# Last conditioned feed-forward as a chain over eight groups with a late output normalisation, and a new order in the last experts

### What does this kernel compute?

```python
# xattn of layer 3, x_text = layernorm(X), y comes from the long convolution
scale_out, shift_out = jnp.split(c_t @ W_film_out + b_film_out, 2, axis=-1)
y = y * (1.0 + mod_gate * scale_out) + mod_gate * shift_out
xt = x_text + y
h = layernorm(xt, g_ffn, b_ffn)
h = jax.nn.gelu(h @ W1 + b1, approximate=False) @ W2 + b2
xt = xt + h
return layernorm(xt, g_norm_out, b_norm_out)        # X += tanh(gate) * this
...
# ffn of layer 3: 8 experts, top 2, 320 rows each
y_fb = jax.nn.gelu(xf @ fw1 + fb1, approximate=False) @ fw2 + fb2
...
    h = jax.nn.gelu(xf[idx] @ W1[e] + b1[e], approximate=False)
    y_e = h @ W2[e] + b2[e]
    y = y.at[idx].add(y_e * (w_e[idx] * valid)[:, None])
```

### What does the change do?

In `film_feed_forward` the hardware loops are gone and the work is a chain over eight groups. The normalised X is made by ScalarE from the scale and shift kept by the attention stage (`rs3`, `nm3`) into a ring of four, so the third set of statistics is not computed. TensorE writes the scales of four blocks at once without the bias row, and VectorE adds the bias and modulates a whole group in four operations, two groups ahead of the feed-forward. The bias b2 is added by GpSimd to a copy of the group and not by a matmul. The output's statistics stay on VectorE, its application goes to ScalarE (two groups late, between two Gelus) and gain, bias and the update of X to GpSimd. In `capacity_experts` eight more fallback units stand ahead of the list, two instead of one go after each of its steps, and a gather is issued ahead of the scatter that it followed.

```diff
-def film_feed_forward(nc, C, x3, y, tg):
+def film_feed_forward(nc, C, x3, y, spare, rs0, nm0, tg):
...
+        st, xb = (spare[:, RING * TOK * j:RING * TOK * (j + 1)].rearrange("p (r k d) -> p r k d", r=RING, k=GRP) for j in range(2))
...
+            def enter(g):
+                pool.wait_ge(xt_ready, g + 1)
+                pool.wait_ge(y_read, done(g - RING))
+                if g >= RING:
+                    pool.wait_ge(out_ready, g - RING + 1)
+                nc.gpsimd.tensor_tensor(xb[:, g % RING, :, :], st[:, g % RING, :, :], over_group(C.rows["L3_b2"]),
+                                        ALU.add).then_inc(xb_ready, 1)
+                NF.root(nc, pool, C, g // 2, g % 2)
+            def leave(g):
+                pool.wait_ge(out_ready, g + 1)
+                v = o[:, g % 2, :, :]
+                nc.gpsimd.tensor_tensor(v, v, over_group(rows[:, 0, :]), ALU.mult).then_inc(shaped, 1)
+                pool.wait_ge(shaped, 2 * g + 1)
+                nc.gpsimd.tensor_tensor(v, v, over_group(rows[:, 1, :]), ALU.add).then_inc(shaped, 1)
+                pool.wait_ge(shaped, 2 * g + 2)
+                nc.gpsimd.tensor_tensor(Xg[:, g, :, :], Xg[:, g, :, :], v, ALU.add).then_inc(left, 1)
+            enter(0)
+            enter(1)
+            for g in range(GROUPS + 2):
+                if g + 2 < GROUPS:
+                    enter(g + 2)
+                if g >= 2:
+                    leave(g - 2)
+                if g < GROUPS:
+                    NO.root(nc, pool, C, g // 2, g % 2)
+            pool.wait_ge(left, GROUPS)
...
-            def modulate(i, u):
-                for k in range(GRP):
-                    b = GRP * u + k
-                    v.wait_ge(film_done, done(BODY * i + b))
-                    nc.vector.tensor_tensor(y2[:, b % 2, :], yt[:, bass.ds(i, 1), b, :], fb[:, b % 2, 0:P],
-                                            ALU.mult).then_inc(vec.done, vec.one())
-                    nc.vector.wait_ge(vec.done, vec.count)
-                    nc.vector.tensor_tensor(y2[:, b % 2, :], y2[:, b % 2, :], fb[:, b % 2, P:2 * P], ALU.add).then_inc(
-                        film_read, 1)
-                    v.wait_ge(film_read, done(BODY * i + b))
-                    nc.vector.tensor_tensor(F.st[:, u, k, :], F.st[:, u, k, :], y2[:, b % 2, :], ALU.add).then_inc(
-                        vec.done, vec.one())
-                nc.vector.wait_ge(vec.done, vec.count)
...
-            def leave(i, u):
-                v.wait_ge(hn_ready, done(2 * i + u))
-                v.wait_ge(closed, done(2 * i + u))
-                nc.vector.tensor_tensor(F.st[:, u, :, :], F.st[:, u, :, :],
-                                        Y[:, u, :].rearrange("p (k d) -> p k d", k=GRP), ALU.add).then_inc(y_read, 1)
-                v.wait_ge(y_read, done(2 * i + u))
-                nc.vector.memset(C.carrier[:, :], 0.0)
...
-                x = C.Xt[:, bass.ds(i, 1), GRP * u:GRP * u + GRP, :].rearrange("p o k d -> p (o k d)")
-                nc.vector.scalar_tensor_tensor(out=x, in0=F.st[:, u, :, :].rearrange("p k d -> p (k d)"), scalar=tg,
-                                               in1=x, op0=ALU.mult, op1=ALU.add).then_inc(vec.done, vec.one())
-                nc.vector.wait_ge(vec.done, vec.count)
...
+            def enter(g):
+                v.wait_ge(film_done, done(g))
+                nc.vector.tensor_tensor(scales[:, :, :, :].rearrange("p k j d -> p k (j d)"),
+                                        fb[:, :, :, :].rearrange("p k j d -> p k (j d)"),
+                                        C.rows["L3_film"][:, 2 * P:4 * P].unsqueeze(1).to_broadcast([P, GRP, 2 * P]),
+                                        ALU.add).then_inc(film_read, 1)
+                v.wait_ge(film_read, done(g))
+                then(nc.vector.tensor_tensor(y2[:, :, :], yg[:, g, :, :], scales[:, :, 0, :], ALU.mult))
+                then(nc.vector.tensor_tensor(y2[:, :, :], y2[:, :, :], scales[:, :, 1, :], ALU.add))
+                v.wait_ge(st_ready, g + 1)
+                x = st[:, g % RING, :, :]
+                nc.vector.tensor_tensor(x, x, y2[:, :, :], ALU.add).then_inc(xt_ready, 1)
+                v.wait_ge(xt_ready, g + 1)
+                NF.statistics(nc, vec, lambda k: st[:, g % RING, k, :], g % 2)
+            def normalise(g):
+                NF.affine(nc, v, vec, g // 2, g % 2)
+                v.wait_ge(turned, done(g - 2))
...
+                    ins = NF.apply(nc, hn[:, g % 2, k, :], st[:, g % RING, k, :], g % 2, k)
...
+            def leave(g):
+                v.wait_ge(xb_ready, done(g))
+                v.wait_ge(closed, done(g))
+                x = xb[:, g % RING, :, :]
+                then(nc.vector.tensor_tensor(x, x, Y[:, g % 2, :].rearrange("p (k d) -> p k d", k=GRP), ALU.add))
+                NO.statistics(nc, vec, lambda k: xb[:, g % RING, k, :], g % 2)
+            def judge(g):
+                if g >= 2:
+                    v.wait_ge(out_ready, g - 1)
+                NO.affine(nc, v, vec, g // 2, g % 2)
+                v.sem_inc(judged, 1)
+            for g in range(2):
+                enter(g)
+                normalise(g)
+            for g in range(GROUPS):
+                if g + 2 < GROUPS:
+                    enter(g + 2)
+                if g >= 1:
+                    judge(g - 1)
+                leave(g)
+                v.sem_inc(y_read, 1)
+                if g + 2 < GROUPS:
+                    normalise(g + 2)
+                if g % 2:
+                    v.wait_ge(vec.done, vec.count)
+                    v.sem_clear(vec.done)
+                    vec.restart()
+            judge(GROUPS - 1)
...
+            def rows_in(g):
+                if g >= RING:
+                    act.wait_ge(hn_ready, done(g - RING))
+                    act.wait_ge(xb_ready, done(g - RING))
+                for k in range(GRP):
+                    b = GRP * g + k
+                    ins = nc.scalar.activation(st[:, g % RING, k, :], Xg[:, g, k, :], ACT.Identity, scale=rs0[:, b:b + 1],
+                                               bias=nm0[:, b:b + 1])
+                ins.then_inc(st_ready, 1)
+            def rows_out(g):
+                act.wait_ge(judged, g + 1)
+                if g >= 2:
+                    act.wait_ge(left, g - 1)
+                for k in range(GRP):
+                    ins = nc.scalar.activation(o[:, g % 2, k, :], xb[:, g % RING, k, :], ACT.Identity,
+                                               scale=NO.rs[:, g % 2, k:k + 1], bias=NO.nm[:, g % 2, k:k + 1])
+                ins.then_inc(out_ready, 1)
+            def take(g):
+                act.wait_ge(opened, done(NC * (g - 2) + NC - 1))
+                act.wait_ge(turned, done(g))
+                nc.scalar.activation(hT[:, g % 2, :], tr[:, :], ACT.Identity, scale=x3["g_ffn"],
+                                     bias=x3["b_ffn"]).then_inc(hT_ready, 1)
+            for g in range(3):
+                rows_in(g)
+            take(0)
+            for g in range(GROUPS):
+                for c in range(NC):
+                    n = NC * g + c
+                    act.wait_ge(closed, done(g - 2))
+                    act.wait_ge(opened, done(n))
+                    nc.scalar.activation(aT[:, g % 2, c, :], U[:, n % 2, :], ACT.Gelu,
+                                         bias=x3["b1"][:, c:c + 1]).then_inc(a_ready, 1)
+                    if c == 1 and g >= 2:
+                        rows_out(g - 2)
+                if g + 1 < GROUPS:
+                    take(g + 1)
+                if g + 3 < GROUPS:
+                    rows_in(g + 3)
+            rows_out(GROUPS - 2)
+            rows_out(GROUPS - 1)
...
+            def film(g):
+                pe.wait_ge(ct_in[g % 2], 16 * (g // 2) + 16)
+                pe.wait_ge(film_read, done(g - 1))
                 for k in range(GRP):
+                    out = fb[:, k, :, :].rearrange("p j d -> p (j d)")
+                    ins = nc.tensor.matmul(out, ctT[:, g % 2, k * P:(k + 1) * P], x3["film"][:, 2 * P:4 * P], start=True,
+                                           stop=True)
+                ins.then_inc(film_done, 1)
+            def turn(g):
+                pe.wait_ge(hT_ready, done(g - 1))
+                pe.wait_ge(hn_ready, done(g))
                 for k in range(GRP):
+                    ins = nc.tensor.transpose(tr[:, k * P:(k + 1) * P], hn[:, g % 2, k, :], C.ident)
                 ins.then_inc(turned, 1)
+            film(0)
+            film(1)
+            turn(0)
+            for g in range(GROUPS):
+                pe.wait_ge(hT_ready, done(g))
                 for c in range(NC):
+                    n = NC * g + c
                     pe.wait_ge(a_ready, done(n - 2))
+                    nc.tensor.matmul(U[:, n % 2, :], x3["W1"][:, c * P:(c + 1) * P], hT[:, g % 2, :], start=True,
+                                     stop=True).then_inc(opened, 1)
+                if g + 2 < GROUPS:
+                    film(g + 2)
```

(125 more changed lines are left out.)

1 line of the change is left out of this document (removed).

### What did one profiled run look like?

How to read it: one execution, slowest core, us unless ns; L and a number is a source line. 1 busy time by engine, 2 the same in 40 slices (tenths; PEclk the granted TensorE clock), 3 DMA queues, 4 the chain that set the end, 5 groups by cost and what they waited for, 6 DMA issues and landing times. The chain is left out here.

```text
span 2752.8 us, 49027 instructions
## 1 busy us (share of the span) xinstructions
PE 2266.6 (82%) x16715; PEld 1640.9 (60%) x16715; DVE 1736.0 (63%) x5433; ACT 1173.1 (43%) x2335; POOL 971.3 (35%) x1236
## 2 busy tenths in 40 slices
PE   6989765994899889977999999799688878776774
PEld 4656545994566656645887888565344446443553
DVE  5878642444899878745665666575888832556642
ACT  3555313662565532213554555465455531111231
POOL 1111164332666548731333333100566530111132
PEclk9999787997899999977999999899577755667687
DMA  7000511114000000010000000000000022000212
GB/s 247 8 8 4 79 42 47 47 47 164 7 7 6 2 1 1 1 25 15 5 9 5 5 5 3 1 1 7 6 15 14 9 70 73 12 8 0 62 51 109
DMA packets 67312, 84.35 MB, mean 31 GB/s; under 512 B 9306, under 2 KB 54972, under 8 KB 66084
## 3 DMA queue, kind: packets, MB, share of 16 engines
q1 hardware_dynamic: 61480, 70.79, 8.7%
q0 software_dynamic: 5632, 10.94, 1.3%
HBM read 55.61 MB, written 26.79 MB: 30 GB/s over the span
## 5 line engine op out<-in xcount | busy, mean ns | idle before, releaser
L1638 POOL TENSOR_TENSOR L_pr<-L_pr,L_rc 128x992 f32<-128x992 f32 (+1 forms) x128 | 130.7, 1042 | 315.2 <-DVE L_rc L1692 315.2
L600 PEld LDWEIGHTS L_T<-sec_const,L_pr 128*128 128x128 f32 x1024 | 116.9, 147 | 98.4 <-issue 64.9
L1677 DVE TENSOR_REDUCE L_mx<-L_S 128x8 f32<-128x992 f32 (+1 forms) x128 | 82.4, 685 | 147.4 <-PE L_S L1838 147.4
L517 ACT ACTIVATE L_pT<-L_T 128x512 f32<-128x512 f32 x256 | 146.2, 602 | 67.7 <-PE L_T L600 65.3
L527 ACT ACTIVATE L_pr<-L_pr 128x1024 f32<-128x1024 f32 x128 | 136.7, 1068 | 86.2 <-DVE L_pr L436 80.9
L600 PE MATMUL L_T<-sec_const,L_pr 128*128 128x128 f32 x1024 | 159.1, 292 | 2.7 <-ACT L_pT L517 0.6
L590 PE MATMUL L_S<-L_kx,L_qk 32*128 32x512 f32 x512 | 151.0, 683 | 8.6 <-issue 4.0
L358 POOL TENSOR_TENSOR L_pr<-L_pr,L_mx 128x1024 f32<-128x1024 f32 x64 | 121.4, 1896 | 92.2 <-DVE L_mx L432 92.2
L612 PE MATMUL L_O<-L_pT,L_V 128*32 128x128 f32 x2048 | 143.0, 285 | 0.0
L616 PE MATMUL L_O<-L_pT,L_units 128*32 128x128 f32 x2048 | 142.9, 285 | 0.0
L1215 DVE TENSOR_TENSOR L0f_hT<-L0f_sg,L0f_U 128x512 f32<-128x512 f32 x72 | 49.5, 688 | 140.3 <-ACT L0f_sg L1289 140.3
(11 more groups left out here) (586 smaller groups left out, 6358.6 us busy)
## 6 DMA issues: line engine op xcount, KB each, us to landing
conv_Tz<-kpad SPq DMA_DIRECT2D x8, 1024.0 KB, 5.6
sec_f<-in_sec_f SPq DMA_DIRECT2D x1, 6692.0 KB, 20.7
L_ctxT<-in_ctxT SPq DMA_DIRECT2D x32, 192.0 KB, 2.6
tile_in<-L0f_blank SPq DMA_DIRECT2D x1, 5200.0 KB, 31.7
L0f_xg<-tile_in SPq DMA_DIRECT2D x80, 65.0 KB, 1.8
sec_f<-in_sec_f SPq DMA_DIRECT2D x1, 4630.0 KB, 14.4
xnT<-tile_out SPq DMA_DIRECT2D x8, 512.0 KB, 6.9
xn<-tile_out SPq DMA_DIRECT2D x8, 512.0 KB, 7.6
```

Of the source, the lines that this page charges most:

```text
L517: nc.scalar.activation(pT[:, m % 2, 4 * half:4 * half + 4, :], T[:, slot(i, key, last), :].rearrange("p (j t) -> p j t", j=4), ACT.Identit ...
L600: ins = nc.tensor.transpose(T[:, slot(i, ("t", m, half), last), j * P:(j + 1) * P], pr[:, m % 4, 4 * p + h, :], C.ident)
L1638: ins = nc.gpsimd.tensor_tensor(pr[:, s % 4, :, cols], pr[:, s % 4, :, cols], rc[:, s % 2, j, :].unsqueeze(2).to_broadcast([P, 8, w]), ALU ...
```

### What were the times without the change?

| | us |
|---|---|
| time, median of 3 runs (range) | 2748.39 (2745.46 to 2763.57) |
| the profiled execution, its time | 2754.53 |
| its span | 2752.8 |
| busy in the span: TensorE, VectorE, ScalarE, GpSimd | 2266.6, 1736.0, 1173.1, 971.3 |
| last feed-forward of the attention block, about | 2316 to 2545 |
| last experts, about | 2545 to 2753 |

### What was expected?

No engine was taken as saturated: TensorE and VectorE wait for each other in the feed-forward. 100 us there plus 22 and 2 in the experts, 124 off 2748, gave 2624; 2630 us was predicted, range 2605 to 2675.

### Did it help?

Run time went down by 4.9%.

The changed kernel takes 2617.77 us, median of 4 runs (2610.77 to 2624.23), against 2752.16 us (2745.46 to 2763.57) for the kernel before, measured beside it: a ratio of 0.9514, 95% interval 0.9485 to 0.9542. That is 134 us less. The profiled execution after took 2624.23 us, its span is 2622.5 us.

A forecast was written before the change was run, and what follows sets the result against it.

The forecast's parts named there:

- Nothing is saturated before; engines wait for each other.: Last feed-forward, 229 us: TensorE busy 165 us at clock 0.69, VectorE 128 us; they wait for each other.
- strongest counter-case: Feed-forward: TensorE's clock stays half, 30 us a group, late list costs 5: 2755 us; within 1% 0.03, slower 0.02.
- Leaves TensorE 12 to 15 us a group, VectorE about 10, ScalarE and GpSimd under 8 us.: Feed-forward, per group: TensorE 15 us, about 12 near full clock; VectorE about 10; ScalarE and GpSimd both under 8.
- 14 us a group for eight groups, 17 us to fill and drain, 129 us.: Feed-forward, work two groups ahead: 112 us for eight groups plus 17 fill and drain, 129 instead of 229 us.
- ScalarE and GpSimd have room, so the moved work is free.: Feed-forward: about 3 and 4 us a group more on ScalarE and GpSimd; no cost to VectorE counted, unstated.
- Gathers ahead of scatters: 22 of 24.7 us.: Experts: third and fourth gathers, issued first, land in time but for 2 to 3 us, giving 22 us.
- Moved fallback units: fill 8.2 us, delay the list by 5, net 2.: Experts: units fill the 8.2 us list wait but delay list and first gather about 5 us; 2 us remain.

### Why was the prediction right?

The forecast was 2630 us, range 2605 to 2675, against 2617.77 measured: 118 to 124 us off were expected and 134 came. The mechanism held, but for one step that was used without being said, that GpSimd's new work costs VectorE nothing; and the closeness of the feed-forward's sum (129 us forecast, 126.4 measured) is in part luck, as two of its terms were off by 15 and 13 us in opposite directions.

**The main cause** is in the feed-forward, which fell from 234 to 126 us; with the feed-forward's change alone the kernel took 2646.6 us, 107 us less than before. Its largest part is the order: the scales and the entry of a group now come two groups ahead of its feed-forward. With every instruction of the kernel after on the same engine, but a group entered only after the turn before it had ended, the stretch took 210.8 us instead of 126.4, and 193.4 us when GpSimd's shaping was kept out of VectorE's way: the order is worth 67 to 84 us. The steps between before and after, by what each kernel has:

| feed-forward | bias matmuls | order | input and output work | us |
|---|---|---|---|---|
| before | yes | old | VectorE | 234.3 |
| bias matmuls left out | no | old | VectorE | 195.5 |
| new order, work back on VectorE | no | new | VectorE | 147.6 |
| after | no | new | ScalarE, GpSimd | 126.4 |
| after's work in the old order, shaping placed well | no | old | ScalarE, GpSimd | 193.4 |
| the same, shaping beside VectorE's small steps | no | old | ScalarE, GpSimd | 210.8 |

The bias matmuls give 39 us by this table, and 32 us against another execution of the kernel before in which only the experts' gathers were changed (227.5 us in this stretch). So a difference of a few us is not told from nothing. The offload gives 21 us in the new order, where the two kernels differ only in that work, the third set of statistics included. Two steps are not taken apart. From the second row to the third (48 us) not only the order changes: the hardware loop goes, the modulation goes from blocks to whole groups, and VectorE adds the scales' bias (9.8 us in the stretch), which the second row leaves out. The same holds between the second row and the fifth: 195.5 and 193.4 us look as if the offload gave 2 us in the old order, but VectorE waits 49.0 us for whole groups of scales in the one and 17.7 us for blocks in the other. What the offload alone is worth in the old order is not shown.

**Point by point.**

- *Nothing is saturated before; engines wait for each other.* Right. The waits between TensorE and VectorE in the feed-forward of the kernel before (us in all, times, longest):

```profile
DVE L3b_y L2815 <- PE L3b_fb L2909: 34.4, 26, 4.5
DVE L3b_st L2838 <- PE L3b_Y L2932: 26.5, 8, 4.9
PE L3b_tr L2916 <- DVE L3b_hn L157: 23.8, 4, 6.0
PE L3b_fb L2906 <- DVE L3b_y L2818: 19.9, 3, 6.8
```

  TensorE's wait for normalised groups is 79.1 us with the new work in the old order and 15.7 us after the change. The granted clock follows: the same 416 matmuls are busy for 101.9 us at 0.71 of full speed with the new work in the old order and 87.9 us at 0.82 after. The forecast's strongest counter-case, a clock that stays at half and 30 us a group, did not come.
- *Leaves TensorE 12 to 15 us a group, VectorE about 10, ScalarE and GpSimd under 8 us.* Too high for TensorE, a little low for VectorE, right for the other two. TensorE is busy 11.0 us a group on average and 9.5 us, without a gap, where its granted clock was 1.00; VectorE 11.1; ScalarE 6.6; GpSimd 7.1.
- *14 us a group for eight groups, 17 us to fill and drain, 129 us.* The sum held, its two terms did not, and that is luck. From the first W1 matmul (2339.12 us) to the last group's (2423.55 us) a group takes 12.1 us on average, 15 us less for eight. Filling takes 17.8 us and the last group with the drain 24.2, so what stands beside eight groups is about 30 us and not 17.
- *ScalarE and GpSimd have room, so the moved work is free.* This step was used without being said, and it is wrong for GpSimd: its three shaping operations hold up VectorE, which the sum had at nothing. Two stretches of the chain, each from one group's first W1 matmul to the next one's, before the shaping starts and with it:

```profile
2351.13:2360.62 9.49, 9.49 (x55) 6.76 (x53) 8.70 (x34) 5.06 (x9) 3.19 (x4) 1.00 0.09 28
...
2371.23:2382.86 11.63, 9.61 (x54) 6.75 (x53) 10.80 (x38) 6.36 (x13) 6.92 (x7) 1.00 0.08 24
```

  In the first TensorE is busy all the time and sets the pace; in the second it waits 2.02 us for VectorE. Not all of the difference is the shaping: VectorE starts on the scales of one group after another at 2356.74 and 2366.96 us, 10.2 us apart, before it and at 2366.96, 2378.59 and 2390.22 us, 11.6 us apart, with it. So the shaping costs 1.4 us a group there; one step of 0.16 us lasts 1.24 us and one of 0.17 us 0.57 us. With the new work in the old order, moving those operations in GpSimd's queue, from beside VectorE's small steps to a stretch where it waits, gave 17.4 us.
- *Gathers ahead of scatters: 22 of 24.7 us.* Right. The waits for the third and fourth gathers, 24.7 us before, are 1.0 us after. Before, the third gather stood in GpSimd's order behind a round of scatters, the first of which kept GpSimd waiting 18.15 us for VectorE's results. With the gathers' order alone in the kernel before they fell to 1.1 us and the experts' stretch by 26.4 us; 3.9 us of that is TensorE's busy time, at a granted clock of 0.80 instead of 0.77, which the forecast did not count.
- *Moved fallback units: fill 8.2 us, delay the list by 5, net 2.* Close. They filled 7.1 us; the first gather is issued 87.8 us into the stretch instead of 84.2; and TensorE, which had not waited for the first gather before, now waits 4.0 us for it. Net, the experts' stretch is 174.8 us against 178.3 with the gathers' order alone, 3.5 us. Together the experts lost 30 us and not 24.

### What carries over to other kernels?

Where two engines both stand at 55 to 70% in a stretch and wait for each other in turn, change the order and look one or two groups ahead: here that was the largest part, 67 to 84 us with the same instructions. Once the order was changed, work taken off VectorE, which then set the pace at 17.1 us a group, gave another 21 us. Work given to GpSimd is not beside VectorE but partly in its place: put GpSimd's elementwise operations where VectorE waits for somebody else. On a queue that serves loads and stores, issue the load of a later round ahead of the store of this one when its buffer is already free.

### What did the runs show of the hardware?

GpSimd's operations held VectorE up, at the level of single instructions. Near the end of the feed-forward of the kernel after, where GpSimd shapes a group with three operations in a row (VectorE, then GpSimd, each by start and duration):

```profile
2412.25 0.16 DVE L152 SCALAR_TENSOR_TENSOR L3b_nf_nm<-L3b_nf_mv,L3b_nf_rs 128x4 f32<-128x4 f32 x1
2412.45 4.32 DVE L157 TENSOR_SCALAR L3b_hn<-xr,L3b_nf_rs,L3b_nf_nm 128x128 f32<-128x128 f32 x4
2416.69 0.15 DVE L144 TENSOR_TENSOR L3b_no_newton<-L3b_no_y 128x4 f32<-128x4 f32 x1
```

```profile
L157 DVE TENSOR_SCALAR L3b_hn<-xr,L3b_nf_rs,L3b_nf_nm x4: 345/1398/1420, 2412.4 to 2415.3; 128x128 f32<-128x128 f32 x4
```

```profile
2412.74 1.26 POOL L2800 TENSOR_TENSOR L3b_o<-L3b_o,L3b_rows 128x512 f32<-128x512 f32 x1
2414.08 1.26 POOL L2802 TENSOR_TENSOR L3b_o<-L3b_o,L3b_rows 128x512 f32<-128x512 f32 x1
2415.42 1.26 POOL L2804 TENSOR_TENSOR X<-X,L3b_o 128x512 f32<-128x512 f32 x1
```

Four applications that take 1.11 us elsewhere took 4.32: the first ran in 0.35 us, most of the others lasted about as long as one GpSimd operation with the gap to the next (1.40 us; GpSimd's operations start 1.34 us apart). The wait of TensorE that they end, 6.95 us, is its longest for a normalised group in the stretch, and 3.2 us of it are this hold-up. A VectorE operation that adds TensorE's result from PSUM, or takes statistics, was not held up beside shaping operations on GpSimd: 0.69 us at 2407.87 us and 0.87 us for four at 2408.60 us, as everywhere. This agrees with the Trainium skill, "SBUF — State Buffer", section "SBUF: two separate sides", by which VectorE and GpSimd share a pair of ports as an exclusive lock that is held for the whole instruction, and VectorE needs it for two inputs in SBUF, against a GpSimd operation that reads SBUF, or for a two-port mode. Here it appears as small steps of 0.16 us that last 1.11 to 1.24 us. These rows show it from VectorE's side only: GpSimd's shaping operations start 1.34 us apart beside VectorE's steps and also where VectorE did nothing.

GpSimd's additions of 128x512 took 1.09 us for the copy with b2 and 1.26 to 1.27 us for the shaping, also where VectorE did nothing (the last three, from 2441.96 us). The operands differ and no run here tells which of them makes the difference.
